# First-pass preparation, demodulation and weight loads rearranged in a fused state-space and attention kernel

### What is the reference?

```python
def _L0_cond_ref(x, t_emb, W_in, W_conv, b_conv, ln_g, ln_b, W_xproj, W_dt, b_dt, A_log, D, W_out):
    xr, gate = jnp.split(x @ W_in.T, 2, axis=-1)            # x: 64 x 128 x 512, inner width 1024
    xc = silu(causal_conv4(xr + t_emb[:, None, :]) + b_conv)
    xn = (xc - mu) / jnp.sqrt(var + 1e-05) * ln_g + ln_b
    Bm, Cm, dt = jnp.split(xn @ W_xproj.T, 3, axis=-1)      # 16 columns each
    dt = jnp.tanh(dt @ W_dt.T + b_dt) * 0.01
    Ad = 1.0 + dt * -jnp.tanh(A_log)
    Bd = Bm * jnp.minimum(jnp.linalg.norm(xn, axis=-1, keepdims=True), 1.0)
    def step(h, inputs):                                    # 128 steps, state 64 x 16 x 1024
        ad, bd, xt, ct = inputs
        h = jnp.clip(h * ad[:, :, None] + bd[:, :, None] * xt[:, None, :], -10.0, 10.0)
        return (h, jnp.einsum('bd,bdh->bh', ct, h))
    y = scan(step) + D * xn
    return y * silu(gate) @ W_out.T

def _L1_cond_ref(x, q_weight, k_weight, v_weight, w_weight, u_weight, styles, num_heads):
    def _dcoef(weight, style):                              # demodulation
        return rsqrt(jnp.einsum('oi,bi->bo', jnp.square(weight), jnp.square(style)) + 1e-8)
    # q, k, v, w, u = products of the normalized, styled x, each column scaled by its _dcoef;
    # 16-head softmax attention between them, and a skip through u
x = x + _L0_cond_ref(x, cond, ...)
x = x + _L1_cond_ref(x, ..., cond, 16)
```

### What was edited?

The preparation is done in two parts: the two groups of the first pass, then the other six. The mean's term is folded into the projection weights, so each of dt, C and B is adjusted by one product and one sum, straight into its own tile. The bounds stay on chip in `chunks` and are not stored. The loads of the first block of the recurrence (x, B, D, raw x) are issued in `projections`. W_out is loaded at the start of `scan`. The gate weights' low part is computed half by VectorE, half by GpSimd. Demodulation is done in `merge` by ScalarE, TensorE and VectorE in quads 1 to 7, and the attention weights are split there by ScalarE and VectorE, in pieces of a quarter from quad 3 on; GpSimd has no work in `merge`. The first eight quads of `merge` are unrolled.

```diff
 coefficients():
-            nc.vector.tensor_copy(k["fold"][:], fold[:]).then_inc(dve, 1)
+            nc.vector.tensor_copy(k["fold"][:], fold[:, 1]).then_inc(dve, 1)
+            nc.vector.scalar_tensor_tensor(out=k["wxg"][:, :, 0:NP], in0=over(fold[:, 0].unsqueeze(1), [P, DC, NP]), scalar=-1.0 / DI,
+                                           in1=k["wxg"][:, :, 0:NP], op0=ALU.mult, op1=ALU.add).then_inc(wx_ready, 1)
...
 projections(), VectorE:
+            adjusted(dt_all, 0, 2, 0, dt_step)
+            adjusted(dt_all, 2, 2, 1, dt_step)
+            dv.wait_ge(turned_dt, 1)
+            nc.vector.tensor_copy(a[:, columns[0]], dtT_ps[0]).then_inc(dtT_copied[0], 1)
+            nc.vector.memset(zeros[:], 0.0).then_inc(zeros_ready, 1)
+            nc.vector.memset(k["b_rows"][32:64], 0.0).then_inc(k["b_cleared"], 1)
+            nc.vector.tensor_copy(k["mask"][:], k["pick_mask"][:]).then_inc(k["mask_ready"], 1)
+            adjusted(c_all, 0, 1, 0, c_step)
+            dv.wait_ge(tanh_a, 1)
+            nc.vector.tensor_scalar(minus_a[:], k["alog"][:], -0.01, None, ALU.mult).then_inc(minus_ready, 1)
+            halved_b(0)
...
+            decays(0)
+            adjusted(c_all, 2, 1, 1, c_step)
+            b_in_parts(0)
+            bounds(0)
+            readers(0)
+            dv.wait_ge(wg_rounded, 1)
+            nc.vector.tensor_tensor(wg_low[:, 2:4], wg_raw[:, 2:4], wg_high[:, 2:4].bitcast(F32), ALU.subtract).then_inc(wg_halved, 1)
+            decays(1)
+            halved_b(1)
+            b_in_parts(1)
+            bounds(1)
+            readers(1)
 GpSimd:
+            root(0)
+            root(1)
             pool.wait_ge(wg_rounded, 1)
-            nc.gpsimd.tensor_tensor(wg_low[:], wg_raw[:], wg_high[:].bitcast(F32), ALU.subtract).then_inc(wg_split, 1)
+            nc.gpsimd.tensor_tensor(wg_low[:, 0:2], wg_raw[:, 0:2], wg_high[:, 0:2].bitcast(F32), ALU.subtract).then_inc(wg_split, 1)
 SyncE:
+            sp.dma_start(wg_raw[:], d["Win"][:, :, DI:2 * DI]).then_inc(wg_loaded, 16)
+            rows_of_x(sp, d, k, 0, k["x_loaded"][0])
...
+            for part in range(2):
+                sp.wait_ge(split, 6 * part + 6)
+                g = slice(groups[part].start, groups[part].stop)
+                for i in range(3):
+                    sp.dma_start(d["bparts"][i, g].rearrange("g t c -> t g c"), b_parts[:, i, columns[part]].rearrange("t (g c) -> t g c", c=P)).then_inc(b_written, 16)
+                if part == 0:
+                    sp.wait_ge(b_written, 48)
+                    sp.wait_ge(k["b_cleared"], 1)
+                    rows_of_b(sp, d, k, 0, k["b_loaded"][0])
+            sp.wait_ge(b_written, 96)
...
 scan(), SyncE, block 0:
+                    sp.dma_start(k["Wout"][0][:], d["Wout"]).then_inc(k["wout_loaded"], 16)
 every block:
-                sp.dma_start(kc[:, par].rearrange("p a g t -> p (a g t)"), d["chunks"][n]).then_inc(kc_loaded[par], 16)
...
 merge(), TensorE, quad 2, chunks 0 to 4 (one i each):
+            def norm_products(i):
+                pe.wait_ge(s["style_squared"], 1)
+                pe.wait_ge(s["squared"], i + 1)
...
+                for c in range(KC):
+                    mm = pe.matmul(norms[i // 2 % 2][place:place + NB, :], style_sq[:, KC * (i >= 3) + c], weight_squares[i][:, c],
+                                   start=c == 0, stop=c == KC - 1)
 VectorE, quad 6 (inverses) and from quad 3 on (pieces):
+                    for i in inverses(q, c):
+                        dv.wait_ge(s["rooted"], i + 1)
...
+                        nc.vector.reciprocal(there, there).then_inc(s["inverted"], 1)
...
+                    for at, i, chunk in pieces(q, c):
...
+                        nc.vector.tensor_tensor(low[:, chunk], raw[:, chunk], high[:, chunk].bitcast(F32), ALU.subtract).then_inc(s["weight_low"], 1)
 ScalarE, quad 1 (squares), quad 2 (roots), from quad 3 on (pieces):
+                        nc.scalar.activation(weight_squares[i][:], raw[:], ACT.Square).then_inc(s["squared"], 1)
...
+                        nc.scalar.activation(rows[there, i], norms[i % 2][there, :], ACT.Sqrt, bias=tiny[there]).then_inc(s["rooted"], 1)
...
+                        nc.scalar.activation(high[:, chunk], raw[:, chunk], ACT.Copy).then_inc(s["weight_high"], 1)
 GpSimd:
-            pool.wait_ge(s["weights_loaded"], 16 * len(attention_weights))
-            for i, (src, (high, raw, low)) in enumerate(attention_weights):
-                nc.gpsimd.tensor_tensor(high[:].rearrange("p c n -> p (c n)"), raw[:].rearrange("p c n -> p (c n)"),
-                                        over(k["powers"][:, 3:4], [P, KC * D]), ALU.mult).then_inc(s["weight_high"], 1)
-                pool.wait_ge(s["weight_high"], i + 1)
-                nc.gpsimd.tensor_tensor(low[:], raw[:], high[:].bitcast(F32), ALU.subtract).then_inc(s["weight_low"], 1)
```

More of the change, by code:

```diff
@@ L530, in projections @@
-        wg_loaded, wg_rounded, wg_split = sem("wg_loaded"), sem("wg_rounded"), sem("wg_split")
+        dtT_first, dt_first = m.ps("dtT_first", [P, 512]), m.ps("dt_first", [P, 512])
+        dtT_later, dt_later, cT_later = (m.ps(n, [P, 1024]) for n in ("dtT_later", "dt_later", "cT_later"))
+        sem = m.sem
+        capped, rooted, tanh_a, minus_ready, zeros_ready = (sem(n) for n in ("capped", "rooted", "tanh_a", "minus_ready", "zeros_ready"))
+        dt_step, c_step, b_step, a_step, run_ready, inverse_ready, bounds_ready, c_ready, split = (sem(n) for n in
+            ("dt_step", "c_step", "b_step", "a_step", "run_ready", "inverse_ready", "bounds_ready", "c_ready", "split"))
@@ L535, in _ @@
+        groups = (range(GP), range(GP, NG))
+        batches = (slice(0, GP * GB), slice(GP * GB, NB))
+        columns = (slice(0, GP * S), slice(GP * S, NG * S))
+        count = (GP * GB, NB - GP * GB)
+        dtT_ps = (dtT_first[:, 0:GP * S], dtT_later[:, 0:(NG - GP) * S])
+        dt_ps = (dt_first[:, 0:GP * S], dt_later[:, 0:(NG - GP) * S])
+        cT_ps = (dt_first[:, 0:GP * S], cT_later[:, 0:(NG - GP) * S])
+        inv_ps = dtT_ps
         @block.vector
         def _(dv):
-            done = 0
@@ L576, in _ @@
[L576 to L609, removed]
+            def adjusted(out, first, kind, part, step):
+                tile = out[:, columns[part]].rearrange("p (b s) -> p b s", s=NS)
+                nc.vector.tensor_tensor(tile, proj[:, batches[part], kind * NS:(kind + 1) * NS],
+                                        over(stats[:, batches[part], 0:1], [P, count[part], NS]), ALU.mult).then_inc(step, 1)
+                dv.wait_ge(step, first + 1)
+                nc.vector.tensor_tensor(tile, tile, over(fold[:, kind * NS:(kind + 1) * NS].unsqueeze(1), [P, count[part], NS]),
+                                        ALU.add).then_inc(step, 1)
@@ new lines, in decays @@
+            def decays(part):
+                dv.wait_ge(tanh_ready, part + 1)
+                tile = a[:, columns[part]]
+                nc.vector.tensor_scalar(tile, tile, minus_a[:], 1.0, ALU.mult, ALU.add).then_inc(a_step, 1)
+                dv.wait_ge(a_step, part + 1)
+                for g in groups[part]:
+                    op = nc.vector.tensor_tensor_scan(run[:, g * S:(g + 1) * S], a[:, g * S:(g + 1) * S], zeros[:], 1.0, ALU.mult, ALU.add)
+                op.then_inc(run_ready, 1)
+                dv.wait_ge(run_ready, part + 1)
+                nc.vector.reciprocal(inverse[:, columns[part]], run[:, columns[part]]).then_inc(inverse_ready, 1)
@@ new lines, in steps_of, with in_chunks, bounds @@
+            def steps_of(tile, part, u):
+                return tile.rearrange("p (h g n t) -> p g h n t", g=GP, n=NTB, t=TB)[:, u]
+            def in_chunks(part, kind, u):
+                h = slice(0, NTB) if part == 0 else slice(NTB, NPASS * NTB)
+                return chunks[:, h, kind, u].rearrange("p (h n) t -> p h n t", n=NTB)
+            def bounds(part):
+                dv.wait_ge(inverse_ready, part + 1)
+                for kind, value in ((0, CLIP), (1, -CLIP)):
+                    for u in range(GP):
+                        op = nc.vector.tensor_scalar(in_chunks(part, kind, u), steps_of(inverse[:, columns[part]], part, u), value, None, ALU.mult)
+                op.then_inc(bounds_ready, 1)
@@ new lines, in readers, with halved_b @@
+            def readers(part):
+                dv.wait_ge(turned_c, part + 1)
+                for u in range(GP):
+                    op = nc.vector.tensor_tensor(in_chunks(part, 2, u), steps_of(cT_ps[part], part, u), steps_of(run[:, columns[part]], part, u), ALU.mult)
+                op.then_inc(c_ready, 1)
+            def halved_b(part):
+                adjusted(b_all, 3 * part, 0, part, b_step)
+                dv.wait_ge(b_step, 3 * part + 2)
+                dv.wait_ge(rooted, part + 1)
+                tile = b_all[:, columns[part]].rearrange("p (b s) -> p b s", s=NS)
```

(185 more changed lines are left out.)

195 lines of the change are left out of this document (54 added, 141 removed).

### Where does the old version spend its time?

The page is one execution under the profiler, slowest core; times in us unless marked ns, Lnnn a source line. Parts: engine busy times, 40 slices in busy tenths (PEclk is TensorE's granted clock), DMA queues, the critical chain, the costliest instruction groups (busy, mean ns, idle before and its releaser), DMA issues. The chain is left out here.

```text
span 3776.0 us, 63999 instructions
## 1 busy us (share of the span) xinstructions
PE 3529.8 (93%) x21992; PEld 2200.9 (58%) x21992; DVE 2867.4 (76%) x3425; ACT 1431.4 (38%) x3671; POOL 1621.8 (43%) x1323
## 2 busy tenths in 40 slices
PE   8999994599999999999997999979999999999997
PEld 6676673333333333333334788867777777777776
DVE  7989886699999999999997655545556565555654
ACT  4887875111111111111111111235555555555554
POOL 1888887365656666666663300012221222212221
PEclk9999996699999999999999999989999999999999
DMA  3555445678788778888786667633233222232321
GB/s 116 174 182 187 167 171 206 127 184 191 188 195 189 191 186 189 186 200 190 186 189 234 228 241 255 237 109 98 87 92 97 94 97 86 87 102 87 103 65 55
DMA packets 296252, 589.85 MB, mean 156 GB/s; under 512 B 62256, under 2 KB 112032, under 8 KB 278176
## 3 DMA queue, kind: packets, MB, share of 16 engines
q1 hardware_dynamic: 242784, 484.95, 46.5%
q10 hardware_dynamic: 48192, 86.01, 7.5%
q0 software_dynamic: 5120, 16.78, 1.1%
HBM read 399.88 MB, written 187.70 MB: 156 GB/s over the span
## 5 line engine op out<-in xcount | busy, mean ns | idle before, releaser
L930 DVE CUSTOM_DVE_ANT_0 sc_state<-sc_state,sc_bx_ps,sc_kc 128x1024 f32<-128x1024 f32 x1016 | 1285.3, 1337 | 8.5 <-PE sc_bx_ps L859 7.3
L887 PE MATMUL sc_y_ps<-sc_state,sc_c_cols 128*32 128x512 f32 x4088 | 545.7, 606 | 1.7 <-POOL sc_c_cols L829 1.7
L859 PEld LDWEIGHTS sc_bx_ps<-sc_x_rows,sc_b_rows 48*128 48x128 bf16 x2048 | 98.1, 92 | 649.1 <-DVE sc_state L930 385.8
L859 PE MATMUL sc_bx_ps<-sc_x_rows,sc_b_rows 48*128 48x512 bf16 x2048 | 400.4, 388 | 34.7 <-POOL sc_b_rows L821 31.6
L962 ACT ACTIVATE sc_gate<-sc_gate_ps 128x512 f32<-128x512 f32 x128 | 76.5, 598 | 933.2 <-issue 837.4
L1562 ACT ACTIVATE at_probs<-at_scores,at_less 128x128 f32<-128x128 f32 x1024 | 362.1, 402 | 83.2 <-DVE at_less L1673 83.2
L326 DVE SCALAR_TENSOR_TENSOR fr_conv<-fr_xr_ps,conv_w,fr_conv 128x508 f32<-128x508 f32 (+2 forms) x384 | 283.6, 742 | 58.7 <-ACT fr_conv L383 49.1
L1306 POOL TENSOR_TENSOR scales<-scales,at_x 128x512 f32<-128x512 f32 x64 | 81.2, 1269 | 501.1 <-DVE scales L1693 501.1
L821 POOL TENSOR_TENSOR sc_b_rows<-sc_b_rows,sc_mask 112x1024 bf16<-112x1024 bf16 x128 | 271.0, 2139 | 56.4 <-DMA sc_b_rows<-bparts 56.4
L1297 POOL TENSOR_TENSOR at_norm<-at_var,powers 128x1 f32<-128x1 f32 x64 | 42.1, 657 | 551.7 <-DVE at_var L1645 551.4
L1562 ACT ACTIVATION_READ_ACCUMULATOR at_probs<-at_scores,at_less 128x1 f32 x1024 | 247.8, 242 | 0.0
(11 more groups left out here) (272 smaller groups left out, 7513.4 us busy)
## 6 DMA issues: line engine op xcount, KB each, us to landing
sc_x_rows<-xparts SPq DMA_DIRECT2D x384, 256.0 KB, 7.4
xparts<-fr_parts SPq DMA_DIRECT2D x384, 128.0 KB, 1.7
xn<-fr_xn SPq DMA_DIRECT2D x64, 512.0 KB, 2.7
sc_dx<-xn SPq DMA_DIRECT2D x256, 128.0 KB, 9.4
gate<-sc_gate ACTq DMA_DIRECT2D x128, 256.0 KB, 6.0
y<-sc_y ACTq DMA_DIRECT2D x256, 128.0 KB, 3.8
me_y<-y SPq DMA_DIRECT2D x32, 1024.0 KB, 9.2
me_gate<-gate SPq DMA_DIRECT2D x64, 512.0 KB, 7.1
```

Of the source, the lines that this page charges most:

```text
L859: mm = pe.matmul(bx_ps[g][:, dh * 512:(dh + 1) * 512], b_rows[rows, par, g, t], x_rows[rows, par, g, t * 512:(t + 1) * 512], start=True, s ...
L887: mm = pe.matmul(y_ps[t // 4][rows, :], c_cols[:, at_par, g, t], state[:, t % 2, g, dh * 512:(dh + 1) * 512], start=t % 4 == 0, stop=t % 4 ...
L930: op = nc.vector._custom_dve(bass.dve_ops.TENSOR_ADD_SAT, out=state[:, t % 2, g], in0=over(zero[:], [P, DI]) if n % NTB == 0 and t == 0 el ...
```

### How fast was the old version?

| what | us |
|---|---|
| median of 3 runs (lowest to highest) | 3775.46 (3772.89 to 3780.38) |
| the profiled execution: its own time, its span | 3777.59, 3776.0 |
| first instruction of `projections`, first state update of `scan` | 630.02, 715.88 |
| last products of the recurrence on TensorE begin | 2020.84 |
| first instruction of `merge` | 2027.84 |
| busy in 720 to 2140: VectorE, TensorE, GpSimd | 1365.46, 1389.19, 856.74 of 1420 |
| TensorE busy in 2110 to 2464 | 354.00 of 354.00 |

### What was expected?

The recurrence was taken as bound by VectorE, with nothing running beside the stretch ahead of it; 3775.5 less 40 there and 5 in the W_out stage gives about 3730 us, range 3714 to 3746.

### What happened to the run time?

The kernel now needs 0.74% less time.

The changed kernel takes 3749.31 us (median of 6 runs, 3745.07 to 3751.36) against 3775.72 us before (6 runs): ratio 0.9926, 95% interval 0.9913 to 0.9939, so 26.4 us faster. The profiled execution took 3749.03 us with a span of 3747.3 us, 28.7 us less than the span before.

A forecast was written before the change was run, and what follows sets the result against it.

The forecast's parts named there:

- 40 us saved ahead of the recurrence: From the preparation's start to the first state update: 46 us instead of 85.8, the row loads hidden behind the second part.
- 5 us in the W_out stage: In `merge`: early weights and removed stalls, less 10 us for added full-precision products, net 5 us off.
- the price of the demodulation products: In `merge`: 20 added full-precision products at about 0.5 us each at full clock, giving back 10 us.
- the idle time that was counted as gain: In `merge`: about 4 us from earlier W_out, and most of the 11 of 50 us that TensorE was idle.
- Its 46 us for the new way: Before the recurrence: first part 14, gate weights 5, second part 15, last store of B 7, mask 4.2, drive 1.
- VectorE's first part with the gate weights: In the preparation: quarter-size steps with the tanh between, about 14 us; gate weights split between VectorE and GpSimd, 5.
- the last store with its landing: At the preparation's end: the last store of B, issue alone 4.6 us before, put at 7 us with landing.
- The second part: In the preparation on VectorE: three quarters of the old scan, reciprocal and split, 15 us.
- the recurrence passes an earlier start on in full: Recurrence, bound by VectorE, busy 1365 of 1420 us: each microsecond of earlier start brings the end forward by as much.
- freeing GpSimd gives back its stalls: In `merge`: TensorE idle 11 of 50 us while GpSimd split weights and a VectorE subtraction stretched to 3.9; most goes.
- The early W_out: In `merge`: weights come before they are asked for, where ScalarE waited 7.9 us; about 4 us saved.
- The rival, that full queues of ScalarE and VectorE starve TensorE by 6 us in each of eight quads,: First eight quads of `merge`: added work in in-order queues costs 6 us each or more, some 3785 us; slower 0.03.

### Why was the prediction wrong?

The prediction was 3730 us, from 40 us saved ahead of the recurrence and 5 us in the W_out stage (`merge`); measured were 3749.3. The gain ahead of the recurrence came, and the W_out stage went the other way: 8.2 us longer instead of 5 shorter. Two terms of the sum for that stage failed, by some 8 us each: the price of the demodulation products, and the idle time that was counted as gain.

**The main cause of the gain** of 26.4 us is the way from the start of the preparation to the first state update, 38.7 us shorter (85.8 to 47.1 us; forecast 40). Traces of four kernels give it in steps. The kernel before took 85.8 us for it; with demodulation alone left out, 71.1, 14.7 less. The changed kernel with the loads of the recurrence's first block put back behind the stage took 61.9, 9.2 less again; with these loads early, 47.1, another 14.8 less. The middle step is the rest of the new preparation (two parts, the mean folded into the weights, the bounds kept on chip); no run takes it apart.

**That the forecast of 40 us came so close is in part luck.** Its 46 us for the new way, measured 47.1, hold two errors against each other. VectorE's first part with the gate weights was put at 19 us and took 21.9; the last store with its landing was put at 7 and took 4.7. The second part (15, measured 15.3) and the mask and drive (5.2, measured 5.1) held. The first error has a row: VectorE's cast of 128x256 elements took 4.36 us beside GpSimd's half of the gate weights and ended 0.15 us after it, where a cast of 128x768 took 0.56 us with GpSimd idle. What the way would be without this stall was not run.

**That the recurrence passes an earlier start on in full** held: it took 1305.0 us before and 1306.5 after, and 1303.7 to 1307.1 in the traces of all eight kernels. Attention took 1309.6 to 1311.4 in them.

**The first step that failed is the price of the 20 demodulation products.** The prediction read that two full-precision products took 1.91 us "at half the clock", and halved that to 0.5 us each, 10 us in all. The preparation was mostly at 0.50, but not in that stretch. Windows of the kernel before, around it and on those rows (length, busy and count of TensorE, weight loads, VectorE, ScalarE, GpSimd, then clock, DMA share, GB/s):

```profile
640.00:648.10 8.10, 7.28 (x35) 7.01 (x35) 6.63 (x7) 0.00 (x0) 4.12 (x1) 0.50 1.02 420
...
648.17:649.90 1.73, 1.73 (x6) 0.79 (x5) 1.15 (x2) 0.00 (x0) 0.00 (x0) 1.00 0.55 218
```

The granted clock was 1.00 (2.4 GHz) while these products ran, after 0.50 (1.2 GHz) in the 8 us before. So 0.95 us was already the price at full clock: 20 make 19 us, and the trace of the changed kernel shows 18.25. With 15 of the 20 products left out the W_out stage was 13.7 us shorter, which is 0.91 each. A product of the same size on operands rounded ahead (fp32r in the rows) starts 0.22 to 0.23 us after the one ahead of it at the same clock, a quarter of that. The Trainium skill, "FP8 and Floating Point Precision", section TensorE Precision Notes, says that true FP32 takes four passes through the array; the trace agrees, 0.91 against 0.23 us.

**That freeing GpSimd gives back its stalls** held. With the split of the attention weights given back to GpSimd the W_out stage was 13.0 us longer, and a subtraction of VectorE took 3.73 us instead of 0.69 while GpSimd read SBUF. The Trainium skill, "SBUF — State Buffer", section Who interferes with whom, says that a VectorE instruction with two SBUF inputs contends with a GpSimd instruction that reads SBUF, and that the later one is blocked until the other ends. The trace agrees: the subtraction ended 0.5 us after GpSimd's instruction, and a product with one operand in PSUM kept its 0.68 us.

**The early W_out was sized about right** (4 us): with W_out loaded in the W_out stage again, that stage was 4.2 us longer.

**The second step that failed is that all the idle time saved would be gain.** The prediction counted 15 us: 4 for W_out, loaded before it is asked for, and 11 that TensorE was idle while GpSimd split weights. TensorE's idle time fell by 7.1 us only (19.5 to 12.4 of 436). Its waits for VectorE did go, from 13.8 to 1.6 us. But 2.2 of the 11 us were a wait for y (the recurrence's output, loaded quad by quad), and the waits for y within the stage grew from 5.5 to 10.7 us. The rows of that wait in quad 1, before and after:

```profile
2065.80 0.66 PE L1070 MATMUL me_side<-ident,me_y 128*128 128x128 f32 x4 [2.16 <-DMA me_y<-y]
```

```profile
2024.07 1.12 PE L1096 MATMUL me_side<-ident,me_y 128*128 128x128 f32 x4 [5.46 <-DMA me_y<-y]
```

And the windows from the stage's first transfer to these rows, before and after, with the columns of the windows above:

```profile
2027.80:2065.80 38.00, 27.34 (x117) 21.45 (x117) 18.70 (x25) 10.78 (x19) 3.91 (x1) 0.83 0.99 392
```

```profile
1989.10:2024.00 34.90, 23.93 (x104) 19.04 (x104) 15.74 (x25) 9.33 (x16) 0.00 (x0) 0.79 0.98 380
```

The transfers are busy for 0.98 to 0.99 of this opening in both kernels. Counted from the first transfer, TensorE was ready for quad 1 after 29.5 us instead of 35.8, 6.3 us sooner, but y was there after 35.0 instead of 38.0, 3.0 us sooner: what TensorE saved beyond that became waiting. The other 2 us of longer waiting lie at the first quad, where 2.7 us of transpositions that had filled the wait are gone. Moving the attention weights' loads one quad later did not help: the same wait then stood in quad 2 with 7.65 us. After the wait the clock was low as well:

```profile
2015.00:2018.60 3.60, 3.60 (x18) 2.65 (x16) 1.98 (x3) 0.63 (x1) 0.00 (x0) 1.00 0.98 407
2018.60:2024.00 5.40, 0.01 (x1) 0.00 (x0) 0.00 (x0) 0.00 (x0) 0.00 (x0) 0.83 1.04 401
2024.00:2026.00 2.00, 1.93 (x7) 1.74 (x8) 0.69 (x1) 0.00 (x0) 0.00 (x0) 0.50 1.01 386
2026.00:2028.00 2.00, 2.00 (x7) 1.52 (x6) 0.69 (x1) 1.98 (x3) 0.00 (x0) 0.50 1.07 401
2028.00:2030.00 2.00, 2.00 (x11) 1.63 (x9) 0.00 (x0) 0.96 (x1) 0.00 (x0) 0.74 0.31 122
```

These are windows of the changed kernel: TensorE does nothing for 5.4 us, the transfers stay full, and TensorE then works at 0.50 for some 5 us.

Put together by TensorE's time in the W_out stage: 18.25 us of products and 0.6 us of a new transposition, less 2.7 us of transpositions that went, is 16.1 us more work; 7.1 us less idle; together 9.0, measured 8.2.

**The rival, that full queues of ScalarE and VectorE starve TensorE by 6 us in each of eight quads,** did not come: in the whole stage TensorE waited 1.6 us for VectorE and not at all for ScalarE.

### What carries over to other kernels?

Work that moves from a stage with idle engines into one whose engine has no slack is paid there in full, whatever it cost before. When a duration is taken from one row to price work elsewhere, read the granted clock of that very row's stretch, not of the stage around it. Idle time that is saved ahead of a wait for a transfer is worth only what the transfer itself comes sooner. Loads for the next stage and work that only sits behind the last result of this one are worth looking for at every block's end: here they were 14.8 and 14.7 us (the loads, and demodulation).

### What did the runs show of the hardware?

The granted clock was at 1.00 for the short products at 648.17 us inside a stage that showed 0.50 before (640.0 to 648.1) and after it (655.6 to 662.7). A wait of 5.4 us with TensorE idle was followed by some 5 us at 0.50; in the kernel before, a wait of 2.2 us for the same load was not, the window from 2065.8 to 2075.0 shows 1.00.

A cast of VectorE with a single operand in SBUF, 128x256, took 4.36 us under a 4.50 us pass of GpSimd over SBUF; 128x768 took 0.56 us with GpSimd idle.
